# The output of a two-dimensional recurrence: GpSimd's add of each diagonal replaced by one accumulating DMA for eight diagonals

## What was changed

`h` goes to `h_rows`, a tile of eight diagonals (two slots), instead of `h`; a whole block of it is added to `out` in DRAM by one accumulating DMA from GpSimd's queue. Stage 2 stores the skewed `x` to `out` itself, and stage 3 stores the fourth image there at its start. `x` is loaded from `out` and normalised in place in three slots. In the second half GpSimd clears the columns left of the diagonals before a slot of `h_rows` is reused.

```diff
-X2_SLOTS = 2
+X2_SLOTS = 3
+H_SLOTS = 2
...
-        x2 = [sb(f"x2_{s}", [P, ROWS, B, HW]) for s in range(X2_SLOTS)]
-        xhat = [sb(f"xhat{s}", [P, ROWS, B, HW]) for s in range(2)]
+        xhat = [sb(f"xhat{s}", [P, ROWS, B, HW]) for s in range(X2_SLOTS)]
+        h_rows = [sb(f"h_rows{s}", [P, B, ROWS, HW]) for s in range(H_SLOTS)]
-        h = [sb(f"h{s}", [P, B, HW + 2]) for s in range(2)]
...
                 if blk >= X2_SLOTS:
-                    sp.wait_ge(out_stored[s], 16 * ROWS * (blk // X2_SLOTS))
+                    sp.wait_ge(x_lo_ready, last_of_block(blk - X2_SLOTS) + 1)
+                if blk >= HW // ROWS:
+                    turned = blk - HW // ROWS
+                    sp.wait_ge(h_added[turned % H_SLOTS], 16 * (turned // H_SLOTS + 1))
...
             load(0)
             load(1)
-            for blk, (d0, rows) in enumerate(blocks):
-                for d in range(d0, d0 + rows):
...
-                        sp.dma_start(out[:, d % HW, :, i0:i0 + n], x2[blk % X2_SLOTS][:, d - d0, :, i0:i0 + n]
-                                     ).then_inc(out_stored[blk % X2_SLOTS], 16)
...
+            for q in range(4):
+                r0, r1 = q * HW // 4, (q + 1) * HW // 4
+                sp.dma_start(out[:, B - 1, r0:r1, :].rearrange("c r i -> c (r i)"), x2_last[:, r0 * HW:r1 * HW]
+                             ).then_inc(x2_stored, 16)
+            for blk in range(2, len(blocks)):
+                load(blk)
...
+            def clear_left(blk):
+                d0, rows = blocks[blk]
+                s = blk % H_SLOTS
+                if blk >= H_SLOTS:
+                    pool.wait_ge(h_added[s], 16 * (blk // H_SLOTS))
+                i0, i1 = max(0, diagonal(d0 - H_SLOTS * ROWS)[0]), diagonal(d0 + rows - 1)[0]
+                pool.memset(h_rows[s][:, :, :, i0:i1], 0.0).then_inc(h_cleared, 1)
+
+            def add_rows(blk):
+                d0, rows = blocks[blk]
+                s = blk % H_SLOTS
+                r0 = d0 % HW
+                pool.wait_ge(h_done, H_STEP * last_of_block(blk) + H_OUT)
+                if blk == 0:
+                    pool.wait_ge(x2_stored, 64)
+                if blk >= HW // ROWS:
+                    turned = blk - HW // ROWS
+                    pool.wait_ge(h_added[turned % H_SLOTS], 16 * (turned // H_SLOTS + 1))
+                pool.dma_start(out[:, :, r0:r0 + rows, :].rearrange("c b r i -> c b (r i)"),
+                               h_rows[s][:, :, 0:rows].rearrange("p b r i -> p b (r i)"), accum_op=ALU.add
+                               ).then_inc(h_added[s], 16)
+
             normalise(0)
-            for k, (d, b0, b1) in enumerate(steps):
...
-                if row == NORM_ROW and b0 == 0 and blk + 1 < len(blocks):
+            for blk in range(len(blocks)):
+                if blk >= HW // ROWS:
+                    clear_left(blk)
+                if blk + 1 < len(blocks):
                     normalise(blk + 1)
-                x = x2[blk % X2_SLOTS][:, row, b0:b1, i0:i0 + n]
-                pool.wait_ge(h_done, H_STEP * k + H_OUT)
-                pool.tensor_tensor(x, x, h[d % 2][:, b0:b1, 1 + i0:1 + i0 + n], ALU.add).then_inc(out_added, 1)
+                add_rows(blk)
...
-            for t in (h[0], h[1], cell[0], cell[1], h_split[0], h_split[1], hsum):
+            for t in (cell[0], cell[1], h_split[0], h_split[1], hsum, h_rows[0], h_rows[1]):
                 dve.memset(t[:], 0.0)
...
-                if d >= 2:
-                    dve.wait_ge(out_added, last_step_of[d - 2] + 1)
-                dve.tensor_tensor(h[d % 2][:, b0:b1, here], packed(gates[k % 2][:, 3], k), packed(tanh_c[k % 2], k),
+                blk, row = divmod(d, ROWS)
+                if row == 0 and b0 == 0:
+                    if blk >= H_SLOTS:
+                        dve.wait_ge(h_added[blk % H_SLOTS], 16 * (blk // H_SLOTS))
+                    if blk >= HW // ROWS:
+                        dve.wait_ge(h_cleared, blk - HW // ROWS + 1)
+                dve.tensor_tensor(h_here(k), packed(gates[k % 2][:, 3], k), packed(tanh_c[k % 2], k),
                                   ALU.mult).then_inc(h_done, 1)
```

More of the change, by code:

```diff
@@ L467, in corner_phases, with stage2 @@
     return th, row, 1, 0, HALO, NT - 1
-def stage2(nc, keep, ln, conv, stats, x_res, w_out, b_out, group_mean, x2_skewed, x2_last):
+def stage2(nc, keep, ln, conv, stats, x_res, w_out, b_out, group_mean, out, x2_last):
     with ExitStack() as ctx:
@@ L628, in _ @@
                     r0, r1 = q * HW // 4, (q + 1) * HW // 4
-                    act.dma_start(x2_skewed[:, b, r0:r1, :].rearrange("c r i -> c (r i)"),
+                    act.dma_start(out[:, b, r0:r1, :].rearrange("c r i -> c (r i)"),
                                   skewed[image][:, r0 * HW:r1 * HW]).then_inc(stored[image], 16)
@@ L760, in lstm_steps, with stage3 @@
     return steps, before
-def stage3(nc, prepared, ln, x2_skewed, x2_last, out):
+def stage3(nc, prepared, ln, x2_last, out):
     steps, before = lstm_steps()
@@ L800, in stage3 @@
         x2_loaded = [sem(f"x2_loaded{s}") for s in range(X2_SLOTS)]
-        out_stored = [sem(f"out_stored{s}") for s in range(X2_SLOTS)]
+        x2_stored = sem("x2_stored")
+        h_added = [sem(f"h_added{s}") for s in range(H_SLOTS)]
+        h_cleared = sem("h_cleared")
         xhat_ready = sem("xhat_ready")
@@ L809, in stage3 @@
         sums_done = sem("sums_done")
-        out_added = sem("out_added")
         A_STEP, A_SIG, A_CAND, A_TANH = 3, 1, 2, 3
@@ L832, in x_row @@
             i0, n = diagonal(d)
-            return xhat[d // ROWS % 2][:, d % ROWS, b0:b1, i0:i0 + n]
+            return xhat[d // ROWS % X2_SLOTS][:, d % ROWS, b0:b1, i0:i0 + n]
         def x_half(k, half):
@@ L860, in span, with h_here, last_of_block @@
             return d0 - (HW - 1), HW
+        def h_here(k):
+            d, b0, b1 = steps[k]
+            i0, n = diagonal(d)
+            return h_rows[d // ROWS % H_SLOTS][:, b0:b1, d % ROWS, i0:i0 + n]
+        def last_of_block(blk):
+            d0, rows = blocks[blk]
+            return last_step_of[d0 + rows - 1]
         @block.sync
@@ L868, in load @@
                 if blk >= X2_SLOTS:
-                    sp.wait_ge(out_stored[s], 16 * ROWS * (blk // X2_SLOTS))
+                    sp.wait_ge(x_lo_ready, last_of_block(blk - X2_SLOTS) + 1)
+                if blk >= HW // ROWS:
+                    turned = blk - HW // ROWS
+                    sp.wait_ge(h_added[turned % H_SLOTS], 16 * (turned // H_SLOTS + 1))
                 r0 = d0 % HW
                 for b in range(B - 1):
-                    sp.dma_start(x2[s][:, 0:rows, b, c0:c1], x2_skewed[:, b, r0:r0 + rows, c0:c1]
+                    sp.dma_start(xhat[s][:, 0:rows, b, c0:c1], out[:, b, r0:r0 + rows, c0:c1]
                                  ).then_inc(x2_loaded[s], 16)
                 last = x2_last[:, r0 * HW:(r0 + rows) * HW].rearrange("p (r i) -> p r i", i=HW)
-                sp.dma_start(x2[s][:, 0:rows, B - 1, c0:c1], last[:, :, c0:c1]).then_inc(x2_loaded[s], 16)
+                sp.dma_start(xhat[s][:, 0:rows, B - 1, c0:c1], last[:, :, c0:c1]).then_inc(x2_loaded[s], 16)
             load(0)
             load(1)
-            for blk, (d0, rows) in enumerate(blocks):
-                for d in range(d0, d0 + rows):
-                    i0, n = diagonal(d)
-                    sp.wait_ge(out_added, last_step_of[d] + 1)
-                    with nc.allow_non_contiguous_dma(reason="the first and last diagonals are one cell"):
-                        sp.dma_start(out[:, d % HW, :, i0:i0 + n], x2[blk % X2_SLOTS][:, d - d0, :, i0:i0 + n]
-                                     ).then_inc(out_stored[blk % X2_SLOTS], 16)
[L887 to L891, removed]
+            for q in range(4):
[4 more added lines that the diff above has]
+                load(blk)
         @block.gpsimd
@@ L897, in normalise @@
                 c0, c1 = span(blk)
-                pool.wait_ge(x2_loaded[blk % X2_SLOTS], 16 * B * (blk // X2_SLOTS + 1))
-                if blk >= 2:
-                    pool.wait_ge(x_lo_ready, last_step_of[(blk - 1) * ROWS - 1] + 1)
+                s = blk % X2_SLOTS
+                pool.wait_ge(x2_loaded[s], 16 * B * (blk // X2_SLOTS + 1))
                 for b in range(B):
-                    op = pool.tensor_scalar(xhat[blk % 2][:, 0:rows, b, c0:c1], x2[blk % X2_SLOTS][:, 0:rows, b, c0:c1],
-                                            ln[:, 0, b:b + 1], ln[:, 1, b:b + 1], ALU.add, ALU.mult)
+                    x = xhat[s][:, 0:rows, b, c0:c1]
+                    op = pool.tensor_scalar(x, x, ln[:, 0, b:b + 1], ln[:, 1, b:b + 1], ALU.add, ALU.mult)
@@ L907, in _ @@
             normalise(0)
-            for k, (d, b0, b1) in enumerate(steps):
-                blk, row = divmod(d, ROWS)
-                i0, n = diagonal(d)
-                if row == NORM_ROW and b0 == 0 and blk + 1 < len(blocks):
+            for blk in range(len(blocks)):
+                if blk >= HW // ROWS:
```

(21 more changed lines are left out.)

## The computation

```python
def col_step(carry, cols):
    h_l, c_l = carry
    pf0, pf1, pi, po, pc, h_u, c_u = cols      # projections of the normalised x, and the row above
    f0 = sigmoid(pf0 + h_u @ uf0)
    f1 = sigmoid(pf1 + h_l @ uf1)
    hsum = h_u + h_l
    it = sigmoid(pi + hsum @ ui)
    ot = sigmoid(po + hsum @ uo)
    cp = tanh(pc + hsum @ uc)
    c = f0 * c_u + f1 * c_l + it * cp
    h = ot * tanh(c)
    return (h, c), (h, c)
...
x = x + _L0_conv_ref(_gn(x), ..., 8)
x = x + _L1_conv_ref(_gn(x), ...)              # col_step over columns, within a scan over rows
```

## Where the time went without the edit

| | before |
|---|---|
| median of 3 runs, us | 2381.67 (2374.07 to 2390.96) |
| the profiled execution's own time, us | 2375.68 |
| its span, us | 2373.9 |
| busy, us: PE / DVE / ACT / POOL | 1873.3 / 1898.7 / 1062.4 / 600.9 |
| chain that ended last: DVE, ACT, PE, POOL | 47%, 7%, 2%, 0% |
| 1200 to 1260 us: PE, DVE, POOL busy, us | 57.05, 53.64, 18.60 |
| 1600 to 1660 us: PE, DVE, POOL busy, us | 54.28, 56.30, 17.07 |
| 1660 to 1720 us: PE, DVE, POOL busy, us | 55.96, 56.40, 16.42 |
| DMA over the span: packets, and those under 512 B | 331,782, 267,792 |

### Profiler output for the unedited kernel

How to read it: one execution, slowest core, us unless ns; L and a number is a source line. 1 busy time by engine, 2 the same in 40 slices (tenths; PEclk the granted TensorE clock), 3 DMA queues, 4 the chain that set the end, 5 groups by cost and what they waited for, 6 DMA issues and landing times.

```text
span 2373.9 us, 52222 instructions
## 1 busy us (share of the span) xinstructions
PE 1873.3 (79%) x20315; PEld 1360.9 (57%) x20315; DVE 1898.7 (80%) x5255; ACT 1062.4 (45%) x2249; POOL 600.9 (25%) x954
## 2 busy tenths in 40 slices
PE   4788786888844755478999888889998888899976
PEld 2333332333311211267898777887787877799875
DVE  3676764676567977778889999999999999988886
ACT  1555553555610000155555545555554454555554
POOL 2333332233211111122223222222212223222221
PEclk9999997899978877679999999999999999999995
DMA  9988886788168889333342222222222222222221
GB/s 223 234 216 223 216 213 158 196 212 218 78 232 324 295 328 345 79 29 46 57 71 52 54 58 60 62 66 66 65 61 61 57 52 51 46 46 57 44 31 12
DMA packets 331782, 296.41 MB, mean 125 GB/s; under 512 B 267792, under 2 KB 304912, under 8 KB 325904
## 3 DMA queue, kind: packets, MB, share of 16 engines
q1 hardware_dynamic: 329808, 267.93, 44.6%
q10 hardware_dynamic: 1728, 25.17, 2.5%
HBM read 191.94 MB, written 92.28 MB: 120 GB/s over the span
## 4 chain that ended last, share of the span: by engine, by line
DVE 47%; ACT 7%; issue 3%; PE 2%; DMA 0%; POOL 0%; SPq 0%; POOLq 0%; ACTq 0%
DVE h_split L1059 9%; DVE kept L1018 7%; DVE cell L1036 7%; DVE h L1046 7%; ACT tanh_c L995 7%; DVE h_split L1050 5%; DVE kept_sum L1023 5%; DVE new L1029 5%; DVE hsum L1069 3%; PE gates_ps L925 2%; ACT gates L987 1%; PE gates_ps L932 0%; DMA x<-skewed_last 0%; SPq L873 0%; POOL xhat L903 0%
## 5 line engine op out<-in xcount | busy, mean ns | idle before, releaser
L925 PE MATMUL gates_ps<-h_split,gate_w_split 128*128 128x28 f16 (+46 forms) x7422 | 454.3, 210 | 109.4 <-DVE h_split L1050 103.7
L925 PE MATMUL gates_ps<-x_split,gate_w_split 128*128 128x26 f16 (+48 forms) x7350 | 529.1, 223 | 2.2 <-DVE x_split L1002 1.9
L241 PE MATMUL conv_ps<-x_in,toep 128*128 128x512 f32 x1024 | 491.0, 636 | 15.3 <-POOL x_in L216 15.3
L915 POOL TENSOR_TENSOR x<-x,h 128x36 f32<-128x36 f32 (+31 forms) x490 | 239.6, 489 | 1014.0 <-DVE h L1046 1011.7
L925 PEld LDWEIGHTS gates_ps<-x_split,gate_w_split 128*128 128x128 f16 x7350 | 461.7, 98 | 9.1 <-DVE x_split L1002 2.0
L925 PEld LDWEIGHTS gates_ps<-h_split,gate_w_split 128*128 128x128 f16 x7422 | 366.8, 97 | 156.5 <-DVE h_split L1050 132.9
L995 ACT ACTIVATE tanh_c<-cell 128x36 f32<-128x36 f32 (+31 forms) x490 | 155.0, 316 | 623.5 <-DVE cell L1036 621.5
L987 ACT ACTIVATE gates<-gates_ps,ps_scale 128x144 f32<-128x144 f32 (+31 forms) x490 | 338.7, 691 | 35.8 <-PE gates_ps L925 33.5
L241 PEld LDWEIGHTS conv_ps<-x_in,toep 128*128 128x128 f32 x1024 | 201.8, 202 | 256.5 <-issue 240.7
L925 PE MATMUL gates_ps<-hsum,gate_w_split 128*128 128x154 f16 (+60 forms) x2169 | 224.1, 248 | 65.6 <-DVE hsum L1069 65.3
L268 ACT ACTIVATE gate<-conv_ps 64x1024 f32<-64x1024 f32 x128 | 130.3, 1018 | 321.5 <-PE conv_ps L241 320.4
(11 more groups left out here) (100 smaller groups left out, 1957.0 us busy)
## 6 DMA issues: line engine op xcount, KB each, us to landing
x_in<-x_tiles SPq DMA_DIRECT2D x32, 1224.0 KB, 8.7
x_in<-x_tiles SPq DMA_DIRECT2D x32, 1219.5 KB, 14.4
conv_scratch<-soft SPq DMA_DIRECT2D x32, 1024.0 KB, 16.2
h_in<-conv_scratch SPq DMA_DIRECT2D x64, 512.0 KB, 3.7
xr_in<-x_res SPq DMA_DIRECT2D x64, 512.0 KB, 4.5
toep<-toeplitz SPq DMA_DIRECT2D x32, 512.0 KB, 15.0
x_scratch<-skewed ACTq DMA_DIRECT2D x8, 2048.0 KB, 17.7
x_scratch<-skewed_last ACTq DMA_DIRECT2D x4, 2048.0 KB, 18.2
```

The costliest lines, as they stand in the source:

```text
L241: mm = pe.matmul(conv_ps[m % CONV_RING][:, bb * TILES:(bb + 2) * TILES], toep[g % SLOTS][:, c, right, :], rhs, start=(right == 0), stop=(r ...
L915: pool.tensor_tensor(x, x, h[d % 2][:, b0:b1, 1 + i0:1 + i0 + n], ALU.add).then_inc(out_added, 1)
L925: return pe.matmul(gate_ps[g], w_split[:, w_half, part, GATES.index(g), :], rhs, start=start, stop=stop, skip_group_check=True)
```

## A guess before measuring

The prediction took a recurrence of 490 steps to be bound mostly by VectorE, in one stretch by TensorE. Its terms, -43 + 6 + 12 + 6 = -19 us, gave 2363 us, range 2330 to 2415 us.

## On the chip

New time over old: 1.0035, so close to no change.

| | before | after |
|---|---|---|
| median of 20 runs each, us | 2382.87 | 2392.26 |
| ratio after to before | | 1.0035, 95% interval 1.0023 to 1.0048 |
| span of the profiled execution, us | 2373.9 | 2382.4 |
| busy, us: PE / DVE / ACT / POOL | 1873.3 / 1898.7 / 1062.4 / 600.9 | 1871.9 / 1876.7 / 1070.6 / 391.1 |
| first to last `h` of the recurrence, us | 994.52 to 2370.50: 1375.98 | 995.41 to 2368.37: 1372.96 |

What follows compares the result with a forecast made beforehand.

Steps and rivals of the forecast that it cites:

- The subtraction that forms the low float16 half of `h`: On VectorE over all steps: without GpSimd's 490 adds it should fall to the product's time, 214.7 to 155.4 us.
- 43 us gained in the recurrence: In the 490 steps: 43 of the 59 us from the shorter subtraction count as gained.
- 6 us at block boundaries: GpSimd's transfer issue and clear between steps in the second half, and the third block's early wait: 6 us together.
- GpSimd's normalisation stays, and still overlaps VectorE for as long: In the recurrence: the normalisation's overlap with VectorE was taken as unchanged, with no time added for it.
- Where TensorE is the fuller engine: In stretches such as 1200 to 1260 us: the shorter subtraction is not worth its full size, 43 of 59 us.
- The larger clear at the start: Before the first step: clearing two tiles of 4,096 elements costs about 8 us, some 6 us of it delaying that step.
- The last transfer at the end: After the recurrence: an accumulating transfer of 1.75 MB must land, instead of the last add and store; 12 us more.
- The rival of the forecast: At 15 second-half boundaries 3 us each and 30 us at the end: about 2415 us; slower by over 1%, chance 0.19.

## Looking back

### Why the prediction was wrong

The main cause: the normalisation of the next block of eight diagonals, four GpSimd operations, now runs behind the issue of the accumulating DMA in GpSimd's queue. There the four lock VectorE out in one piece, for 2.7 to 5.0 us in 19 of 31 blocks, instead of one at a time. Moved to the fourth diagonal of the block and otherwise unchanged, it let the recurrence (from the first `h` to the last) fall by 44.9 us, from 1372.96 to 1328.10 us, and the kernel to 2348.78 us, 0.9826 of the time before instead of 1.0035. Normalising first and issuing the DMA after it gave 38.7 us; putting the DMA issue in front of the moved normalisation took 42.4 us away again.

Point by point, for the forecast of 2363 us, 19 us less than before, against 2392.26 us measured, 9 us more. The time lies within the range of 2330 to 2415 us, but on the other side of the kernel before:

- The subtraction that forms the low float16 half of `h` should fall to the time of the product `h`, once GpSimd's adds no longer run beside it: right. Over all steps it fell from 214.7 to 148.7 us, 66 us where 59 us were forecast, and the product takes 148.3 us.
- 43 us gained in the recurrence, less 6 us at block boundaries: this is the term that missed, by 34 us. The recurrence gained 3.0 us.
- The step that failed is "GpSimd's normalisation stays, and still overlaps VectorE for as long". The prediction gave no reason for it; the four operations and their sizes are indeed the same, but not what they stand behind. Before the change the normalisation followed an add in the fourth diagonal, and four VectorE instructions lost about 0.8 us each. After it, one VectorE instruction took 5.00 us instead of 0.39 us, and TensorE then waited 3.90 us (before: 2.35 us) and ran for 3 us at a granted clock of 0.51. With the normalisation all but left out the recurrence took 1274.13 us, so it costs 98.8 us behind the DMA issue and 54.0 us away from it. With it moved away from the issue, the recurrence gains 47.9 us where 37 us were forecast.
- Where TensorE is the fuller engine, the shorter subtraction is not worth its full size: right, and there the new stall weighs most. In the six blocks that start with 25 to 65 cells a diagonal, where TensorE is mostly the fuller engine, the time from the first `h` of a block to that of the next became 18.5 us longer together; with the normalisation moved it was 2.0 us shorter than before. The fourteen blocks that start with 73 cells up to the longest diagonal and down to 79 gained 27.6 us together, and 50.5 us with the normalisation moved.
- The larger clear at the start, 6 us: 5.4 us measured. The last transfer at the end, 12 us: 10.6 us. Block boundaries, 6 us: VectorE waited 4.6 us for GpSimd's clear, and the accumulating DMA was never what it waited for.
- The rival of the forecast was that slow accumulating transfers, or a slow issue of them, make VectorE wait at the block boundaries, with 2415 us. (Its terms give 2420 us if the 45 us at boundaries replace the 6 us.) It named the right neighbourhood and a wrong cause: a 2 MB transfer landed in 14.2 us, and the issue by itself cost VectorE nothing that shows, no instruction over 0.69 us with the normalisation all but left out. The issue hurt by what stood behind it.

The Trainium skill's page "SBUF — State Buffer", section "Who interferes with whom", says that a VectorE instruction with two inputs in SBUF contends with a GpSimd instruction that reads SBUF; its section "SBUF: two separate sides" says that whichever starts first has the port pair that the two engines share for its whole instruction, and the other is blocked until then. The trace before agrees for three of the four VectorE instructions that lost time to one normalisation: those that form `new`, `cell` and `h` have two inputs in SBUF and lost 0.7 to 0.8 us each. The fourth, which forms the high float16 half of `h`, lost 0.9 us with one input. In the changed kernel one VectorE instruction was blocked across four GpSimd operations, 5.00 us, and the measurement decides.

What stays open is how GpSimd keeps its hold. The first operation's record begins 0.72 us after that of the issue, which runs for 1.23 us, and at all 19 stalls each of the next three begins 0.19 to 0.59 us before the one ahead has ended. Away from the issue the records overlap by at most 0.03 us, and a wait after each operation, which leaves a gap of 0.10 us, ends the long stall (1337.42 us instead of 1372.96 us from first to last `h`). That fits a port that never comes free between operations that overlap, but no run shows the arbitration itself, nor why they overlap behind an issue. Of two wide normalisations of the changed kernel that gave VectorE its turns although they stood behind an issue, the one at 1627 us overlaps least (0.14, 0.07 and 0.01 us), which points the same way; the one at 2040 us overlaps by 0.72 to 0.92 us, and it, like two in the kernel with the issue moved, is not explained. Whether any DMA issued by GpSimd does this, or only an accumulating one, was not tried.

### What to carry to other kernels

An operation that a change leaves alone is not left alone if its neighbours in its engine's queue change: look at what it will stand behind, and price it there. Where GpSimd and VectorE both work from SBUF, do not put a run of GpSimd operations right behind an accumulating DMA that GpSimd issues; put it ahead of the issue, move it by some steps, or wait between its operations. After a change that frees an engine, compare the groups that the diff did not touch: here two lines that nobody had edited had grown by 20 and 25 us, and the longest single instructions in them ran while GpSimd normalised behind a DMA issue.

### What the runs showed of the hardware

- Four GpSimd operations can hold VectorE off across their boundaries: 2.7 to 5.0 us in one VectorE instruction of the changed kernel, nearly as long as the four together (5.00 us beside 5.23 us). At these stalls the operations' records overlap by 0.19 to 0.59 us; where they overlapped by 0.03 us or less, VectorE got a turn after each.
- An accumulating DMA of 2 MB from SBUF to DRAM landed in 14.2 us while the recurrence ran; stage 2's plain stores of the same size took 18.0 us in their busier stretch. VectorE never waited for it.
- A stall of VectorE costs a second time: after 3.9 us without work TensorE's granted clock was 0.51 for 3 us, and nine matmuls took 1.84 instead of 1.05 us. It fell in the kernel before too, to 0.68 over 3 us after a wait of 2.35 us, but less often: from 1040 to 2260 us the mean granted clock was 0.99 before, 0.96 after, and 0.98 with the normalisation moved.
- GpSimd's clear, which writes only, slowed no VectorE instruction in the kernel without normalisation: over all clears none took over 0.69 us. It is not harmless everywhere. In the kernel that normalises ahead of the issue, all 16 clears begin 0.03 to 0.04 us after VectorE's high half of `h`, which has one input, and that took 0.78 us at 32 columns (at 2297.01 us) instead of 0.18 us in the step before.
- Four GpSimd operations of one element each took 3.13 us in the records where the first began 0.73 us after a DMA issue (at 1576.54 us), and 1.33 us where it began 1.91 us after one (at 1017.12 us). Why is not shown.
